# Routing and dispatch of the first expert layer, batch by batch

### What does this kernel compute?

```python
x = x + jnp.tanh(g_xattn[0]) * _L0_xattn_ref(_layernorm(x), ctx_2048, mask, wq, bq, ...)
x = x + jnp.tanh(g_ffn[0]) * _L0_ffn_ref(_layernorm(x), gate_w, shared_gate_w, w13, w2, se_gate_up_w, se_down_w)
x = x + jnp.tanh(g_xattn[1]) * _L1_xattn_ref(_layernorm(x), ctx_2048, decay, W_in, b_in, W_out, ...)
x = x + jnp.tanh(g_ffn[1]) * _L1_ffn_ref(_layernorm(x), gate_w, router_bias, W1, W3, W2, sw1, sw3, sw2)

def _L0_ffn_ref(x, ...):                       # 1024 tokens, E = 60, I = 176, I_sh = 704
    gu = x @ se_gate_up_w.T
    shared = silu(gu[:, :I_sh]) * gu[:, I_sh:] @ se_down_w.T
    shared = shared * sigmoid(x @ shared_gate_w.T)
    probs = softmax(x @ gate_w.T)
    weights, sel = top_k(probs, 4)
    for each expert e:
        gu_e = x @ w13[e].T
        h = silu(gu_e[:, :I]) * gu_e[:, I:]
        acc += cw[:, e] * (h @ w2[e].T)        # cw: the top-4 weights, zero elsewhere
    return shared + acc
```

### Which lines change?

Routing of the first expert layer works on one batch (two tiles) at a time: choose (top 4 of the logits, membership), positions (matmuls over the tiles so far) and place (slots and weights). Batches 0 and 1 are routed between the attention steps of batches 2 and 3, batches 2 and 3 after the last step. The softmax is no longer normalised before the choice: exponentials of the four chosen logits are divided by the sum. GpSimd scatters 8 entries per batch, in four calls. The mean state and the summaries of the second attention layer move between attention steps, and the last batch's small jobs use PSUM banks 4 to 7. Of the first layer's shared MLP, the half of tiles 0 to 3 is done before the experts, its gating product on VectorE; the half of tiles 4 to 7 follows the last expert tile, its gating product on GpSimd. Expert weights are requested after the last attention transpose, two batches of rows are stored earlier.

```diff
-        for b in range(B):
-            here = [("k0", b + 1), ("k1", b + 1), ("r1", b - 1), ("v0", b + 1), ("cx", b + 1), ("v1", b + 1), ("q", b + 1),
-                    ("qt0", b + 1), ("r0", b), ("qt1", b + 1), ("co", b - 1), ("op", b - 1), ("x", b - 2)]
-            JOBS += [(j, c) for j, c in here if 0 <= c < B]
-        JOBS += [("r1", B - 1), ("co", B - 1), ("op", B - 1), ("x", B - 2), ("x", B - 1)]
+        for b in range(B - 1):
+            here = [("k0", b + 1), ("v0", b + 1), ("k1", b + 1), ("r1", b - 1), ("x", b - 2), ("v1", b + 1), ("cx", b + 1), ("lg", b - 2),
+                    ("q", b + 1), ("co", b - 1), ("qt0", b + 1), ("r0", b), ("qt1", b + 1), ("op", b - 1), ("ps", b - 2)]
+            JOBS += [(j, c) for j, c in here if c >= 0]
+        JOBS += [("x", 1), ("r1", 2), ("lg", 1), ("sm", 0), ("co", 2), ("ps", 1), ("op", 2), ("r0", 3), ("ss", 0), ("ss", 1)]
+        TAIL = {("x", 2): 4, ("r1", 3): 7, ("lg", 2): 5, ("co", 3): 7, ("op", 3): 6, ("ps", 2): 4, ("x", 3): 7, ("lg", 3): 6, ("ps", 3): 7}
+        JOBS += list(TAIL)
         X0_CODED, W_CODED, DIAG_READY, SETUP_DONE = 1, 2, 3, 4
-        BY_ACT = ("k0", "k1", "qt0", "qt1", "cx", "co", "x")
+        BY_ACT = ("k0", "k1", "qt0", "qt1", "cx", "co", "x", "lg")
...
+            def gate_up(y, half):
+
                 f = fs[y.n]
-
+                first = half * len(y.chunks)
                 for c, (c0, n) in enumerate(y.chunks):
-                    gp.wait_ge(f["up_act"], c + 1)
-                    gp.wait_ge(f["up_free"], c + 1)
-                    gp.tensor_tensor(sh_h[0:n, c, :], sh_act[0:n, c % 2, :], sh_up[0:n, c % 2, :], ALU.mult).then_inc(f["h_made"], 1)
-                gp.wait_ge(f["slots_ready"], 1)
+                    m = first + c
+                    gp.wait_ge(f["up_act"], m + 1)
+                    gp.wait_ge(f["up_free"], m + 1)
+                    gp.tensor_tensor(sh_h[0:n, c, :], sh_act[0:n, m % 2, :], sh_up[0:n, m % 2, :], ALU.mult).then_inc(f["h_made"], 1)
+
+            def dispatch(y, ready, tiles):
+                f = fs[y.n]
+                gp.wait_ge(f["slots_ready"], ready)
                 gp.wait_ge(blank, 32)
-                for i in range(NT):
+                for i in tiles:
...
+                if y.n:
+                    gp.wait_ge(f["sh_free"], HT)
+                    step.done(gp.tensor_scalar(sh_y[:], sh_y[:], tg[:, 2 + y.n:3 + y.n], None, ALU.mult))
+                    gp.tensor_tensor(x_sb[:, 0:HT, :], x_sb[:, 0:HT, :], sh_y[:], ALU.add).then_inc(f["shared_added"], 1)
...
-                if b > 1:
-                    update(b - 2)
                 if b:
                     code_o(b - 1)
                 if b + 2 < B:
                     next_x(b + 2)
-            update(B - 2)
+                if b == B - 1:
+                    dispatch(L0, 1, range(0, QT))
+                if b:
+                    update(b - 1)
+            dispatch(L0, 2, range(QT, 2 * QT))
             power(var_o, B)
-            for y in LAYERS:
-                dispatch(y)
-                experts(y)
+            dispatch(L0, 3, range(2 * QT, 3 * QT))
+            dispatch(L0, 4, range(3 * QT, NT))
+            experts(L0)
+            gate_up(L0, 1)
+            gate_up(L1, 0)
+            dispatch(L1, 1, range(NT))
+            experts(L1)
...
+            def choose(c):
+
+                lo, hi = c * QT, (c + 1) * QT
+                lg = logits_b[:, c % 2, :, 0:E0]
+                dve.wait_ge(job_act, taken_count("lg", c))
+                for i in range(QT):
+                    step.add(V.max(top8[:, lo + i, :], lg[:, i, :]))
+                step.wait()
+                V.tensor_scalar(neg_max[:, lo:hi], top8[:, lo:hi, 0], -1.0, None, ALU.mult).then_inc(f0["r_max"], 1)
+                for i in range(QT):
+                    step.add(V.max_index(idx8[:, lo + i, :], top8[:, lo + i, :], lg[:, i, :]))
+                step.wait()
+                step.done(V.tensor_copy(idxf[:, lo:hi, :], idx8[:, lo:hi, :]))
+                for i in range(QT):
+                    step.add(V.tensor_tensor(hot_b[:, i], bc(iota_e[:], 1, K0), bc(idxf[:, lo + i, 0:K0], 2, E0), ALU.is_equal))
+                step.wait()
+                with nc.allow_low_precision(reason="a sum of zeros and at most a one"):
+                    for i in range(QT):
+                        step.add(V.tensor_reduce(member[:, lo + i, :], hot_b[:, i].rearrange("p k e -> p e k"), AX.X, ALU.add))
+                step.wait()
+                dve.sem_inc(f0["mem_ready"], 1)
+
+            def place(c):
+
+                lo, hi = c * QT, (c + 1) * QT
+                src = bank[job_bank("ps", c)]
+                dve.wait_ge(job_full, done_count("ps", c))
+                step.add(V.scalar_tensor_tensor(out=pos_b[:], in0=src[:, 0:QT * E0].rearrange("p (t e) -> p t e", t=QT), scalar=float(L0.cols),
+                                                in1=bc(iota_e[:], 1, QT), op0=ALU.mult, op1=ALU.add))
+                if c == B - 1:
+                    step.add(V.tensor_copy(cnt[:], src[:, 128:128 + E0]))
+                step.wait()
+                dve.sem_inc(job_dve, 1)
+                for i in range(QT):
+                    step.add(V.tensor_tensor(hot_b[:, i], hot_b[:, i], bc(pos_b[:, i, :], 1, K0), ALU.mult))
+                step.wait()
+                dve.wait_ge(f0["r_act"], c + 1)
+                step.add(V.tensor_reduce(slotf[:, lo:hi, :].rearrange("p t k -> p (t k)"), hot_b[:].rearrange("p t k e -> p (t k) e"), AX.X, ALU.add))
+                step.add(V.tensor_reduce(den[:, lo:hi, 0], probs[:, lo:hi, :], AX.X, ALU.add))
+                step.add(V.tensor_scalar(den[:, lo:hi, 1], sh_gate_x[:, lo:hi], 1.0, None, ALU.add))
+                step.wait()
+                step.add(V.tensor_copy(slot[:, lo:hi, :], slotf[:, lo:hi, :]))
+                step.done(V.reciprocal(den[:, lo:hi, :], den[:, lo:hi, :]))
+                for i in range(lo, hi):
+                    step.add(V.tensor_scalar(entry[0][:].bitcast(F32)[:, i, :, 2], wexp[:, i, :], den[:, i, 0:1], tg[:, 2:3], ALU.mult, ALU.mult))
+                step.add(V.tensor_scalar(sh_gate_x[:, lo:hi], den[:, lo:hi, 1], tg[:, 2:3], None, ALU.mult))
+                step.wait()
+                dve.sem_inc(f0["slots_ready"], 1)
...
+                if k == 3 and b == B - 1:
+                    mean_state()
+                    choose(1)
...
+                if k == 5 and b == B - 1:
+                    place(1)
+                    dve.wait_ge(fs[0]["x_ready"], 2)
+                    take_output(2, 4)
...
+            gate_up(0)
+            place(2)
+            gate_up(1)
+            choose(3)
+            gate_up(2)
+            place(3)
+            for m in range(3, len(L0.chunks)):
+                gate_up(m)
...
-                    shared_out(y, y.late[i])
-                    if i == 0:
+                    if i >= HT and y.n == 0:
+                        shared_out(y, (i,))
+                    if y.n:
+                        shared_out(y, y.late[i])
+                    if i == 0 and y.n:
...
+            shared_out(L0, range(HT))
+            plan(L0)
+            owners(L0)
+            experts(L0)
+            for q, (lo, hi) in enumerate(MIX):
+                combine(L0, lo, hi)
+                mix(q, lo, hi)
+            route(L1)
+            shared(L1)
+            experts(L1)
+            for lo, hi in MIX:
+                combine(L1, lo, hi)
...
+            def soften(c):
+
+                f = fs[0]
+                act.wait_ge(f["r_max"], c + 1)
+                for i in range(QT):
+                    t = c * QT + i
+                    step.add(A.activation(probs[:, t, :], logits_b[:, c % 2, i, 0:L0.E], ACT.Exp, bias=neg_max[:, t:t + 1]))
+                    step.add(A.activation(wexp[:, t, :], top8[:, t, 0:L0.K], ACT.Exp, bias=neg_max[:, t:t + 1]))
+                step.add(A.activation(sh_gate_x[:, c * QT:(c + 1) * QT], logits_b[:, c % 2, :, L0.E], ACT.Exp, scale=-1.0))
+                step.wait()
+                act.sem_inc(f["r_act"], 1)
...
+            take_xn(B - 2)
+            take_logits(B - 2)
+
+            def silu_shared(y, m):
+
+                f, n = fs[y.n], y.chunks[m % len(y.chunks)][1]
+                act.wait_ge(f["up_full"], m + 1)
+                A.activation(sh_act[0:n, m % 2, :], bank[2 * (m % 2)][0:n, :], ACT.Silu).then_inc(f["up_act"], 1)
+
+            def silu_first(m):
+
+                if m >= 2:
+                    act.wait_ge(fs[0]["up_free"], m - 1)
+                silu_shared(L0, m)
+
+            def silu_second(m):
+
+                f, nch = fs[0], len(L0.chunks)
+                n = L0.chunks[m % nch][1]
+                if m >= nch + 2:
+                    act.wait_ge(f["h_made"], m - nch - 1)
+                silu_shared(L0, m)
+                A.copy(sh_up[0:n, m % 2, :], bank[2 * (m % 2) + 1][0:n, :]).then_inc(f["up_free"], 1)
+
+            silu_first(0)
             take_codes("co", B - 1, QT)
```

(193 more changed lines are left out.)

279 lines of the change are left out of this document (142 added, 137 removed).

### Where does the old version spend its time?

The page is one execution under the profiler, slowest core; times in us unless marked ns, Lnnn a source line. Parts: engine busy times, 40 slices in busy tenths (PEclk is TensorE's granted clock), DMA queues, the critical chain, the costliest instruction groups (busy, mean ns, idle before and its releaser), DMA issues.

```text
span 642.5 us, 10719 instructions
## 1 busy us (share of the span) xinstructions
PE 519.7 (81%) x3402; PEld 352.5 (55%) x3402; DVE 361.0 (56%) x1058; ACT 228.2 (36%) x460; POOL 303.9 (47%) x302
## 2 busy tenths in 40 slices
PE   3899999999997998934999999999840338929992
PEld 1567677666665645402777767777520323516772
DVE  6897879887985587101444444444178746113435
ACT  3376758666772221100232323333211232102330
POOL 2230151263155047777777777777300002768750
PEclk9999999999997798975999999999885558968997
DMA  8300202200000710001788988887260000725935
GB/s 293 119 35 2 68 1 82 94 3 1 3 3 0 224 45 2 2 2 41 232 275 257 237 257 262 268 268 229 90 269 1 0 0 1 246 69 180 307 141 197
DMA packets 40735, 77.14 MB, mean 120 GB/s; under 512 B 8786, under 2 KB 16666, under 8 KB 40560
## 3 DMA queue, kind: packets, MB, share of 16 engines
q1 hardware_dynamic: 31664, 63.82, 30.9%
q0 software_dynamic: 9024, 12.72, 6.5%
HBM read 69.79 MB, written 14.57 MB: 131 GB/s over the span
## 4 chain that ended last, share of the span: by engine, by line
PE 65%; DVE 11%; POOL 8%; DMA 7%; issue 5%; ACT 3%; SPq 0%; POOLq 0%; DVEq 0%; ACTq 0%
PE bank L1693 15%; PE bank L1711 10%; PE bank L1513 9%; POOL table L524 7%; PE bank L1499 6%; PE bank L1528 5%; PE bank L1666 4%; PE bank L1701 3%; PE bank L1683 3%; PE bank L1414 2%; PE bank L1422 2%; DMA stage<-in_w 2%; DVE stage L1112 2%; PE bank L1620 1%; DVE st L1120 1%
## 5 line engine op out<-in xcount | busy, mean ns | idle before, releaser
L1693 PE MATMUL bank<-stage 128*128 128x352 f32 x312 | 111.1, 480 | 1.7 <-DMA stage<-in_w 0.9
L535 POOL DMA_INDIRECT token_y<-stage,table_sb x78 | 79.8, 1024 | 31.8 <-issue 18.0
L529 POOL DMA_INDIRECT stage<-rows_x,table_sb x78 | 79.3, 1017 | 27.9 <-issue 18.9
L770 DVE CUSTOM_DVE_ANT_0 stage<-bank,stage 128x512 f32<-128x512 f32 x128 | 80.7, 687 | 15.2 <-PE bank L1499 12.3
L1225 ACT ACTIVATE stage<-bank 128x512 f32<-128x512 f32 x128 | 69.5, 598 | 47.5 <-PE bank L1513 47.5
L1711 PE MATMUL bank<-stage,e_hT 88*128 88x256 f32 x312 | 81.6, 383 | 1.0 <-DVE e_hT L1055 1.0
L1048 DVE TENSOR_TENSOR e_h<-e_act,bank 128x176 f32<-128x176 f32 x78 | 26.3, 337 | 87.3 <-ACT e_act L1307 87.3
L1513 PEld LDWEIGHTS bank<-ident,stage 128*128 128x128 f32 x512 | 55.2, 141 | 35.2 <-issue 32.8
L1513 PE MATMUL bank<-ident,stage 128*128 128x128 f32 x512 | 69.9, 278 | 3.1 <-ACT stage L1225 2.7
L1307 ACT ACTIVATE e_act<-bank 128x176 f32<-128x176 f32 x78 | 24.7, 317 | 134.1 <-PE bank L1693 134.1
L1711 PEld LDWEIGHTS bank<-stage,e_hT 88*128 88x128 f32 x312 | 59.9, 192 | 22.7 <-DVE e_hT L1055 1.5
(11 more groups left out here) (220 smaller groups left out, 714.0 us busy)
## 6 DMA issues: line engine op xcount, KB each, us to landing
stage<-in_w SPq DMA_DIRECT2D x30, 704.0 KB
stage<-in_w SPq DMA_DIRECT2D x48, 352.0 KB
stage<-token_y SPq DMA_DIRECT2D x4, 1024.0 KB, 8.0
stage<-in_w SPq DMA_DIRECT2D x18, 176.0 KB
stage<-in_ctxT SPq DMA_DIRECT2D x4, 512.0 KB, 4.3
stage<-in_mask SPq DMA_DIRECT2D x4, 512.0 KB, 8.0
stage<-token_y SPq DMA_DIRECT2D x4, 512.0 KB, 5.5
rows_x<-xn SPq DMA_DIRECT2D x6, 256.0 KB, 9.8
```

The costliest lines, as they stand in the source:

```text
L529: gp.indirect_dma_start(out=xg[:, u, :], out_offset=None, in_=xn_dram[y.n][:, :], in_offset=bass.IndirectOffsetOnAxis(column[:, 0:1], 0), ...
L535: gp.indirect_dma_start(out=y_dram[y.n][:, :], out_offset=bass.IndirectOffsetOnAxis(column[:, 1:2], 0), in_=e_y[:, u, :], in_offset=None, ...
L770: V.tensor_tensor_reduce(out=z_sb[:, s % 2, j, :], in0=bank[j][:], in1=mask[:, b % 2, k // 4, :], scale=-1.0, scalar=BIG, op0=ALU.add, op1 ...
L1693: last = M.matmul(bank[2 + u % 2][:, 0:2 * I_EXP], xgT[:, u, c, :], w13[:, u, c, :], start=(c == 0), stop=(c == CC - 1))
```

### What were the times without the change?

| | before |
|---|---|
| median of 3 runs | 643.73 us (642.61 to 644.67) |
| the profiled execution | 644.25 us, its span 642.5 us |
| PE busy | 519.7 us (81%) |
| DVE busy | 361.0 us (56%) |
| ACT busy | 228.2 us (36%) |
| POOL busy | 303.9 us (47%) |
| chain that ended last | PE 65%, DVE 11%, POOL 8%, DMA 7%, issue 5%, ACT 3% |

### Did it help?

Change in run time: +2.9%.

The changed kernel took 662.32 us (median of 4 runs, 660.53 to 663.89) against 643.66 us for the kernel before in the same comparison: a ratio of 1.0289, 95% interval 1.0256 to 1.0322. It is slower by 19 us, where 36 us less had been forecast.

The account below looks back on a forecast made before the run. The prediction took the kernel, where the change acts, as bound by one chain on one engine after another. From 643.7 us it took 48 off, added 9 in attention and 3 behind the experts: 608 us, range 597 to 621.

Parts of the forecast that it names:

- 48 us off the chain behind attention: From attention's end to the experts: 24 of 32 scatters, summary, logits, shared matmuls and routing leave the chain, saving 48 us.
- forecast 32.4: Scatters after the last slots: only 8 of 32 remain there, so 24 go under attention or batch 3's routing, 32.4 us.
- forecast 15.7: Between attention and the last slots: routing 3 us sooner, 4.7 us of summary and some 8 us of other work gone.
- 9 us for what goes into attention: In attention: TensorE, with 3.4 us slack in 46, gets about 8 us more, VectorE 15 us; charged 9 us.
- 3 us behind the experts: Behind the last expert tile: 24 up matmuls of 627 ns, 15 us, and six Silu steps before ScalarE's first root; charged 3 us.
- strongest way to the other side: Whole kernel: in-order queues stall attention, GpSimd waits behind scatters and the tail costs more, giving 652 us; no chance stated.
- stalls of nine added jobs: In attention, within the 652 us case: each of nine added jobs stalls it by about 4 us, 36 us in all.
- GpSimd's power for batch 3: In GpSimd's queue, within the 652 us case: this operation waits behind 8 scatters, costing 10.8 us.
- 10 us in the tail: At the tail, within the 652 us case: it costs 10 us.
- The expert stage, taken as unchanged: Expert tiles of the first layer: they stay as they are, as does the second layer, with no time gained or lost.

### Why was the prediction wrong?

**The main cause.** Attention grew by 49.9 us, from 197.8 to 247.7 us at its last copy, where the prediction had charged 9. That cancels the 52 us won by routing and scattering earlier. The losses ahead of and behind the experts, 11.8 and 12.7 us, made the kernel slower. Three orders in the queues account for more than the whole loss: with the value projections of batches 0 and 1 back in their old steps, the transposes and logits of batch 1 one step later and the plan of the extra tiles ahead of the shared tiles, and with all routing, scatters and the late half of the shared MLP left as they were, the kernel took 634.6 us, a ratio of 0.9835 (0.9775 to 0.9896) to the kernel before, where the changed kernel took 662.3. In the profiled executions the forecast was missed by 52 us: 41 in attention, 12 ahead of the experts and 10 behind them; 4 more than forecast were won up to the last scatter, 4.5 in the expert stage and 1.6 in the rest.

**What was right.** The prediction took 48 us off the chain behind attention, by 24 of 32 scatters and the jobs beside them. From the last copy of attention to the start of the last scatter the traces have 89.5 us before and 37.3 after: 52.2 us. Both halves of it came near the forecast: from the last slots to the last scatter 43.6 us became 10.1 (33.5 less, forecast 32.4), and from attention to the last slots 45.9 became 27.2 (18.7 less, forecast 15.7).

**The term that failed: 9 us for what goes into attention.** It was formed from TensorE's slack (3.4 us in the last 46) and the busy time that moves in, as if attention were one engine with a fill level. It is a ring: TensorE's scores wait for VectorE's last ones, VectorE's wait for scores, ScalarE's for both, and one PSUM bank hands the side jobs along in a fixed order. A wait in one queue is handed to the others: where TensorE stood 3.0 us for the bank, ScalarE and VectorE then stood 4.7 and 4.9 us for TensorE. The traces show it as less work per time: in the 46 us from 150 on, TensorE is busy for 36.65 us, where it was 42.63. What the 49.9 us are made of:

- *The value jobs, about 13 us.* The diff moves the value projections one to two steps ahead, and the prediction passed over that as neutral. The second half of the keys must then wait until VectorE has emptied bank 7, which comes behind its next score. Put into the kernel before by itself, this order lengthened the first three batches by 12.8 us and the time from 644.9 to 657.8 us (ratio 1.0234, 1.0154 to 1.0315). By the medians that is more than half of the whole loss, from a part that routes nothing. Putting it back in two batches of the changed kernel gave 9.9 us in attention and 8 in the time.
- *TensorE in front of rows that are not ready, about 9 us, 5.7 shown by experiment.* The transposes of batch 1 stand in the step in which VectorE first takes the moments that GpSimd needs for the same rows. Moved one step on, attention ended 5.7 us sooner and 4.0 us of the wait were left. The time fell by 3 us only, and that is within the uncertainty.
- *VectorE's routing, 8 us.* Left out entirely, attention ended 8.1 us sooner. The prediction had counted 15 us of VectorE work and charged it and TensorE's together with 9; that part of the charge was fair.
- *The rest, some 20 us,* has no experiment of its own. With the routing left out, batch 2 still takes 53.2 us where the new value order alone has 47.9, and batch 3 takes 17 us more than before, 9 of which are the wait for batch 1's rows. The other jobs newly placed between those steps (logits, positions, mean state, summaries) are in the same stretches; which of them costs what stays open.

*The clock* runs through all four. The prediction left it out, and attention had run at a granted clock of 1.00 throughout. In the changed kernel it is 0.93 in the mean over 224 us; with two levels, the lower half the upper, that makes some 31 us at the lower one. One stretch of the same code, with the same 3.0 us wait of TensorE in it, took 10.6 us at a mean of 0.84 and 8.9 us at 1.00, which is 1.7 us for about 3.4 us at the lower level. At that price the clock makes some 15 of the 49.9 us. This is an estimate, and no experiment holds the clock fixed.

**The term that was missing: the plan, 9 us.** Before, VectorE planned the extra tiles while GpSimd scattered, off the chain. The change puts the plan behind the shared tiles and straight ahead of the experts, where TensorE stood for 10.6 us. The call stands in the diff, and the prediction gave it no time. Running the plan before the shared tiles are taken moved the first expert matmul from 307.9 to 298.0 us and the time from 662.3 to 653.4 us.

**The term that was mis-sized: 3 us behind the experts.** The prediction took 24 up matmuls at 627 ns as 15 us, nearly hidden. The profile has each of these fp32 matmuls as two records that overlap, and 627 ns is the length of one: 24 calls of the code are x48 in the chain and take 22.69 us. The row that gave the 627 ns says so too: 67.6 us busy for 144 records is 0.47 us each, 22.5 us for 48. ScalarE's Silu steps follow these matmuls and stand ahead of its first square root in its queue, so that the root follows the last expert matmul by 27.1 us instead of 14.4. Without this half of the MLP the kernel took 649.4 us, 13 less. The mechanism was named, its size was wrong by four.

**The rival.** The prediction's strongest way to the other side, 652 us, had three terms: stalls of nine added jobs (36 us), GpSimd's power for batch 3 (the inverse square root in its layer norm) behind 8 scatters (10.8 us), and 10 us in the tail. The first and the third came about in size, at 50 and 12.7, the first not as it was told: some 13 of the 50 us come from jobs that were moved and not added. The second did not come about: in the changed kernel the power starts at 259.93 us, 1.3 us after the last scatter ahead of it ends, and the profile has it wait for VectorE's variance. The stated range, 597 to 621 us, left this way out altogether; a stage with TensorE at 93% and fixed queues on four engines gave no ground for that.

The expert stage, taken as unchanged, got 4.5 us shorter (158.7 to 154.2 us from its first to its last matmul). Of these, 2.4 us were gained by the first matmul of its third tile, and the granted clock in its first 9.6 us was 0.58 before and 0.86 after; no experiment takes this apart, and the rest stays open.

**With the Trainium skill.** The Trainium skill, "Trainium Architecture — The Big Picture", section "Inside one NeuronCore", says that each engine has its own instruction stream and that they synchronize only through semaphores. The traces agree, with the consequence that counts here: TensorE's queue stood for 2.98 us at one matmul whose bank was not free, with the transposes behind it. The Trainium skill, "ScalarE: Activation LUTs", section "What ACT_TABLE_LOAD costs", gives about 1283 ns for a load and 1380 ns more for a drain. The load is 1.28 us in every trace here; the drain is not seen: in the changed kernel the load starts at 487.87 us, right after a copy, and the square root runs at 489.16.

### What carries over to other kernels?

Work moved into a full stage is not priced by the free time of its engines, and waits in such a stage can cost clock besides. Follow each moved job through every queue: what must be ready when it comes up, who empties its bank, and what of the stage stands behind it. Diff the order of all queues, also where the change moves something "only" by one step, and look for work that was hidden behind what the change takes away. Before multiplying the mean length of a record by a count of calls, set the count of the profile against the calls in the code, or divide the busy time by the count.

### What did the runs show of the hardware?

The fp32 matmuls looked at stand in the profile as two records each, fp32 transposes as one: the 24 calls of the shared MLP's up projection are x48, the 128 scores of attention x256, its 512 transposes x512. The records overlap: of the up projection one lasts 0.59 us at the median, and 24 of them in a row, 12 calls of 512 columns, took 10.54 us at a granted clock of 1.00 (from 271.38 us), 0.88 us a call. The 24 calls behind the experts took 22.69 us, 0.95 us a call, with the clock at 0.60 in the mean for the first 4.3 us. In attention the same 61 matmul records made TensorE busy for 5.93 us at a granted clock of 1.00 and for 7.62 us at 0.84, each time with a wait of 3.0 us in the stretch. ScalarE went from a copy through a table load to the square root in 1.29 us (487.87 to 489.16). GpSimd's scatters of the table follow one another every 1.26 us, 0.96 us of it busy (283.72 and 284.98 us in the changed kernel).
